# Three buffers for the split expert weights, and a reordered opening with bias, skip and rotations regrouped

**Profiler page.** How to read it: one execution, slowest core, us unless ns; L and a number is a source line. 1 busy time by engine, 2 the same in 40 slices (tenths; PEclk the granted TensorE clock), 3 DMA queues, 4 the chain that set the end, 5 groups by cost and what they waited for, 6 DMA issues and landing times. The chain is left out here.

```text
span 933.2 us, 13407 instructions
## 1 busy us (share of the span) xinstructions
PE 833.9 (89%) x4320; PEld 559.7 (60%) x4320; DVE 645.2 (69%) x1600; ACT 527.9 (57%) x1161; POOL 432.1 (46%) x454
## 2 busy tenths in 40 slices
PE   2977878988789999999999999999999976899887
PEld 1566666866655556556565565565655565677665
DVE  7686666756778776767766768767688474775666
ACT  4445344544466766665666666666666543454443
POOL 2532568867324333332433424333335242697765
PEclk9878989989999999999999999999999997998999
DMA  6001263264000000000000000000000301622301
GB/s 203 3 1 25 62 120 88 60 195 189 0 1 1 1 1 1 1 1 1 1 2 1 1 1 1 1 2 1 23 13 1 70 1 42 120 83 57 85 1 45
DMA packets 51140, 35.14 MB, mean 38 GB/s; under 512 B 2640, under 2 KB 48592, under 8 KB 51072
## 3 DMA queue, kind: packets, MB, share of 16 engines
q1 hardware_dynamic: 51072, 34.30, 14.0%
HBM read 33.04 MB, written 1.25 MB: 37 GB/s over the span
## 5 line engine op out<-in xcount | busy, mean ns | idle before, releaser
L1200 POOL TENSOR_SCALAR prob<-prob,inv_total 128x512 f32<-128x512 f32 x256 | 175.0, 697 | 309.7 <-DVE inv_total L967 309.7
L720 POOL TENSOR_TENSOR hid_lo<-hid,hid_hi 128x512 fp32r<-128x512 f32 x128 | 190.6, 1504 | 153.7 <-ACT hid_hi L543 151.6
L1106 ACT ACTIVATE prob<-prob,peak 128x512 f32<-128x512 f32 x256 | 185.9, 726 | 46.4 <-DVE peak L978 46.4
L978 DVE CUSTOM_DVE_ANT_0 prob<-bank,bias_band 128x512 f32<-128x512 f32 x256 | 166.5, 688 | 28.8 <-PE bank L870 22.9
L597 DVE TENSOR_TENSOR hid<-silu,bank 128x512 f32<-128x512 f32 x128 | 87.3, 684 | 107.2 <-PE bank L245 89.3
L536 ACT ACTIVATE silu<-bank 128x512 f32<-128x512 f32 x128 | 76.4, 598 | 123.3 <-PE bank L245 123.3
L243 PE MATMUL bank<-xT_hi,w_hi 128*128 128x512 f32 x256 | 110.9, 433 | 36.4 <-POOL w_lo L710 29.8
L899 PE MATMUL bank<-probT,v 128*64 128x512 f32 x512 | 137.4, 617 | 0.0
L881 PE MATMUL bank<-ident,prob 128*128 128x128 f32 x1024 | 134.3, 274 | 3.0 <-ACT probT L1112 1.8
L881 PEld LDWEIGHTS bank<-ident,prob 128*128 128x128 f32 x1024 | 118.1, 141 | 21.6 <-issue 5.4
L624 DVE TENSOR_TENSOR hid<-hid,gate_all 128x512 f32<-128x512 f32 x118 | 120.5, 1023 | 8.5 <-DMA gate_all<-gates 0.7
(11 more groups left out here) (156 smaller groups left out, 1269.9 us busy)
## 6 DMA issues: line engine op xcount, KB each, us to landing
gate_all<-gates SPq DMA_DIRECT2D x59, 256.0 KB, 5.6
bias_band<-bias_rows SPq DMA_DIRECT2D x16, 448.0 KB, 8.8
w_raw<-in_w_gate SPq DMA_DIRECT2D x16, 128.0 KB, 2.3
w_raw<-in_w_up SPq DMA_DIRECT2D x16, 128.0 KB, 2.4
w_raw<-in_w_down SPq DMA_DIRECT2D x16, 128.0 KB, 2.5
x_res<-in_x SPq DMA_DIRECT2D x4, 256.0 KB, 5.2
out<-x_res SPq DMA_DIRECT2D x4, 256.0 KB, 2.3
wqT<-in_WqT SPq DMA_DIRECT2D x1, 512.0 KB, 6.1
```

The lines of the kernel that those rows point to most:

```text
L720: nc.gpsimd.tensor_tensor(m["hid_lo"][:, pos % 2, half, :], m["hid"][:, pos % deep, half, :], m["hid_hi"][:, pos % 2, half, :].bitcast(F32 ...
L978: nc.vector.tensor_tensor_reduce(out=prob[:, buf, h, :], in0=bank[2 * (n % 2) + h][:, :], in1=row_bias, scale=-1.0, scalar=NEG_START, op0= ...
L1106: nc.scalar.activation(prob[:, buf, h, :], prob[:, buf, h, :], ACT.Exp, bias=peak[:, buf, h:h + 1], scale=-1.0, accum_out=total[:, buf, h: ...
L1200: nc.gpsimd.tensor_scalar(prob[:, buf, h, :], prob[:, buf, h, :], inv[:, buf, h:h + 1], 1.0, ALU.mult, ALU.mult).then_inc(a_n, 1)
```

**Starting point.**

| | before |
|---|---|
| median of 3 runs | 932.55 us (930.68 to 934.95) |
| the profiled execution's own time | 934.97 us |
| span of the profile | 933.2 us |
| mean granted TensorE clock | 0.952 |
| TensorE matmuls busy | 833.9 us, 89% |
| VectorE busy | 645.2 us, 69% |
| ScalarE busy | 527.9 us, 57% |
| GpSimd busy | 432.1 us, 46% |

**Computes.**

```python
...
dt = jnp.exp(log_dt)
mag = jnp.exp(-jnp.exp(log_Lam_real) * dt)
Lbar_r, Lbar_i = mag * jnp.cos(Lam_imag * dt), mag * jnp.sin(Lam_imag * dt)
# s[t] = Lbar * s[t-1] + dt * B x[t], complex, along the sequence
y = einsum(SR, C_real) - einsum(SI, C_imag) + D * x
ssm = y @ W_out.T + b_out
...
topk_vals, topk_idx = jax.lax.top_k(xt @ router_w.T, 2)
g = sigmoid(topk_vals); g = g / (g.sum(-1) + 1e-10)
for e in range(8):
    h = silu(xt @ w_gate[e]) * (xt @ w_up[e])
    out = out + ge[:, None] * (h @ w_down[e])
...
x = x + ssm(layernorm(x))
x = x + ffn(layernorm(x))
x = x + attention(layernorm(x))
x = x + ffn(layernorm(x))
```

**Modification.** The split weights get three buffers instead of two, used in turn, and the steps of a layer are numbered 0 to 31 with one table of their order. The pieces of a weight split (gate, up, down) are spread one per step from the steps in SPLIT_AT on. The hidden product keeps four buffers in all steps, where it had two in the later ones. In the opening the first layer norm of chunks 0 and 1 stands ahead of the angles on VectorE. The output bias and the skip term of the SSM are accumulated in PSUM by TensorE, by a product with a row of ones and by one with the scaled output weights, ahead of the state's own output. VectorE makes both rotations (cosine and sine) in one operation of twice the width, in each direction. Loads, casts, transposes and the first steps of both expert layers stand in another order.

```diff
-        bank = [ctx.enter_context(nc.psum_tensor(f"bank{i}", [P, BANK], F32)) for i in range(8)]
+        psum = ctx.enter_context(nc.psum_tensor("psum", [P, 8, BANK], F32))
+        bank = [psum[:, i, :] for i in range(8)]
...
-        times, ang, rnd, absang, cosT, sinT, uc, us = (slot(i) for i in range(8))
-        z, zc, zs = (slot(i, 2).rearrange("p (b s) -> p b s", b=2) for i in (8, 10, 12))
+        times, ang, rnd, absang, cosT, sinT = (slot(i) for i in range(6))
+        turn = slot(4, 2).rearrange("p (r s) -> p r s", r=2)
+        ut = slot(6, 2).rearrange("p (r s) -> p r s", r=2)
+        z = slot(8, 2).rearrange("p (b s) -> p b s", b=2)
+        zt = slot(10, 4).rearrange("p (b r s) -> p b r s", b=2, r=2)
...
-                "w_hi": place(w_hi, f"w_hi{k}", [P, 2, EW], F32R),
-                "w_lo": place(w_lo, f"w_lo{k}", [P, 2, EW], F32R),
+                "w_hi": [place(at, f"w_hi{k}{i}", [P, EW], F32R) for i, at in enumerate(w_hi)],
+                "w_lo": [place(at, f"w_lo{k}{i}", [P, EW], F32R) for i, at in enumerate(w_lo)],
...
-            expert_buffers(0, hid_hi=R(0), hid_lo=R(8), hid=R(16), silu=R(32), y_sum=R(36), w_hi=R(44), w_lo=R(50),
-                           w_raw=R(56), routing=R(62), gate_all=R(68)),
+            expert_buffers(0, hid_hi=R(0), hid_lo=R(8), hid=R(16), silu=R(32), y_sum=R(36),
+                           w_hi=[R(44), R(47), R(84)], w_lo=[R(50), R(53), R(41)], w_raw=R(56), routing=R(62),
+                           gate_all=R(68)),
             expert_buffers(1, hid_hi=QK_AT, hid_lo=QK_AT + H * P, hid=IN_BAND(40), silu=WV_AT, y_sum=R(0),
-                           w_hi=IN_BAND(6), w_lo=IN_BAND(12), w_raw=IN_BAND(0), routing=IN_BAND(18),
-                           gate_all=IN_BAND(24)),
+                           w_hi=[IN_BAND(6), IN_BAND(9), R(68)], w_lo=[IN_BAND(12), IN_BAND(15), R(71)],
+                           w_raw=IN_BAND(0), routing=IN_BAND(18), gate_all=IN_BAND(24)),
...
+        ORDER = [[(2 * i + par_, c) for i, pair in enumerate([first, BY_EXPERT, BY_EXPERT, BY_CHUNK]) for par_, c in pair]
+                 for first in (BY_CHUNK, LAST_CHUNK_LATE)]
+        assert HALF == 4 and all(len(set(o)) == len(o) == STEPS_K for o in ORDER)
+        FIRST = [[min(s for s in range(STEPS_K) if o[s][0] == e) for e in range(E)] for o in ORDER]
+        LAST = [[max(s for s in range(STEPS_K) if o[s][0] == e) for e in range(E)] for o in ORDER]
+        W_BUFS = 3
+        DEEP = 4
+        PIECES = [(0, FH), (FH, 2 * FH), (2 * FH, EW)]
+        SPLIT_AT = [[None, None, 3, 6, 10, 14, 18, 22], [None, None, 3, 7, 10, 14, 18, 22]]
+        def splits(k, s):
+            return [(e, s - SPLIT_AT[k][e]) for e in range(2, E) if 0 <= s - SPLIT_AT[k][e] < 3]
...
+        def gate_up(pe, k, s, half):
+            q, (e, c) = MOE[k], ORDER[k][s]
+            w_hi, w_lo = weights_of(k, e)
             tok = slice(c * BANK, (c + 1) * BANK)
-            if half == 0 and first_of(order, pos):
-                pe.wait_ge(q["wu"], 2 * i + par_ + 1)
-            if half == 0 and first and par_ == 0:
+            if half == 0 and s == FIRST[k][e]:
+                pe.wait_ge(q["wu"], e + 1)
+            if half == 0 and e == 0:
                 pe.wait_ge(LN[2 * k + 1]["lo"], c + 1)
-            if not (first and pos == 0):
+            if s > 0:
                 pe.wait_ge(q["mul"], 2 * s - 1 + half)
             for w, name in ((0, "g"), (1, "u")):
                 col = slice(w * FH + half * P, w * FH + (half + 1) * P)
-                three(pe, bank[2 * half + w][:, :], m["w_hi"][:, par_, col], m["w_lo"][:, par_, col], xh[:, tok],
+                three(pe, bank[2 * half + w][:, :], w_hi[:, col], w_lo[:, col], xh[:, tok],
                       xl[:, tok]).then_inc(q[name], 1)
...
+        def weight_high(act, k, e, piece):
             q, m = MOE[k], MEM[k]
             lo, hi = PIECES[piece]
-            act.wait_ge(q["ld0"] if par_ == 0 else q["ld1"], 48 * (i + ahead) + 48)
-            if not first:
-                if piece == 2:
-                    act.wait_ge(q["d"], 8 * (i + ahead) - (2 if par_ == 0 else 0))
-                elif par_ == 0:
-                    act.wait_ge(q["u"], 16 * (i + ahead) - 4)
+            act.wait_ge(q["ld0"] if e % 2 == 0 else q["ld1"], 48 * (e // 2) + 48)
+            if e >= W_BUFS:
+                if piece < 2:
+                    act.wait_ge(q["u"], 2 * LAST[k][e - W_BUFS] + 2)
                 else:
-                    act.wait_ge(q["u"], 16 * (i + ahead))
-            nc.scalar.copy(m["w_hi"][:, par_, lo:hi], m["w_raw"][:, par_, lo:hi]).then_inc(q["sp"], 1)
-        def scalar_step(act, k, i, pos, pieces, deep=2, deep_before=2):
-            s = 8 * i + pos
+                    act.wait_ge(q["d"], LAST[k][e - W_BUFS] + 1)
+            nc.scalar.copy(weights_of(k, e)[0][:, lo:hi], m["w_raw"][:, e % 2, lo:hi]).then_inc(q["sp"], 1)
...
+        def scalar_step(act, k, s):
             silu_of(act, k, s, 0)
-            high_of(act, k, s - 1, (pos - 1) % 8, 1, deep_before if pos == 0 else deep)
+            high_of(act, k, s - 1, 1)
             silu_of(act, k, s, 1)
-            high_of(act, k, s, pos, 0, deep)
-            for par_, ahead, piece in pieces.get(pos, ()):
-                weight_high(act, k, i, par_, ahead, piece)
+            high_of(act, k, s, 0)
+            for e, piece in splits(k, s):
+                weight_high(act, k, e, piece)
...
-        def load_weights(sp, k, e, i, par_, first=False):
+        def load_weights(sp, k, e):
             q, w_raw = MOE[k], MEM[k]["w_raw"]
-            if not first:
-                sp.wait_ge(q["wd"], 2 * i + par_ - 1)
-            ld = q["ld0"] if par_ == 0 else q["ld1"]
-            sp.dma_start(w_raw[:, par_, 0:FH], t["w_gate"][e]).then_inc(ld, 16)
-            sp.dma_start(w_raw[:, par_, FH:2 * FH], t["w_up"][e]).then_inc(ld, 16)
-            sp.dma_start(w_raw[:, par_, 2 * FH:EW].rearrange("p (m d) -> p m d", m=MT),
+            if e >= 2:
+                sp.wait_ge(q["wd"], e - 1)
+            ld = q["ld0"] if e % 2 == 0 else q["ld1"]
...
-        def pool_step(pool, k, i, pos, pieces, deep=2, first=False):
-            s = 8 * i + pos
-            low_of(pool, k, s, pos, 0, deep, first and pos < 2)
-            for par_, ahead, piece in pieces.get(pos, ()):
-                weight_low(pool, k, 2 * (i + ahead) + par_, par_, piece)
-            low_of(pool, k, s, pos, 1, deep, first and pos < 2)
+            nc.gpsimd.tensor_tensor(m["hid_lo"][:, s % 2, half, :], m["hid"][:, s % DEEP, half, :],
+                                    m["hid_hi"][:, s % 2, half, :].bitcast(F32), ALU.subtract).then_inc(q["hl"], 1)
         def experts_pool(pool, k):
-            for pos in range(8):
-                pool_step(pool, k, 0, pos, FIRST_PIECES, 4, True)
-            for i in range(1, HALF - 1):
-                for pos in range(8):
-                    pool_step(pool, k, i, pos, MIDDLE_PIECES)
-            for pos in range(8):
-                pool_step(pool, k, HALF - 1, pos, LAST_PIECES)
-        A_BANK = [7, 6, 7, 7]
+            for s in range(STEPS_K):
+                low_of(pool, k, s, 0)
+                for e, piece in splits(k, s):
+                    weight_low(pool, k, e, piece)
+                low_of(pool, k, s, 1)
...
             load_x(0)
+            load_x(1)
             sp.dma_start(times, t["times"][0:1, :].to_broadcast([P, S])).then_inc(ld_times, 16)
-            load_x(1)
             sp.dma_start(ident[:, :], t["ident"]).then_inc(ld_ident, 16)
             sp.dma_start(par[:, :], t["ssm_par"]).then_inc(ld_par, 16)
+            sp.dma_start(wqT[:, :, :], t["WqT"].rearrange("(g p) d -> p g d", p=P)).then_inc(ld_wq, 16)
             load_x(2)
             load_x(3)
-            sp.dma_start(iota8[:, :], t["iota8"][0:1, :].to_broadcast([P, E])).then_inc(ld_attn, 16)
-            for dst, src in ((oh[:, :], t["onehot"]), (table[:, :], t["table"]),
-                             (wqT[:, :, :], t["WqT"].rearrange("(g p) d -> p g d", p=P)),
-                             (wkT[:, :, :], t["WkT"].rearrange("(g p) d -> p g d", p=P)),
-                             (wv[:, :], t["Wv"]),
-                             (wo[:, :, :], t["Wo"].rearrange("(g p) d -> p g d", p=P))):
-                sp.dma_start(dst, src).then_inc(ld_attn, 16)
-            for e in range(2):
-                load_weights(sp, 0, e, 0, e, True)
-            sp.wait_ge(s_ev, 2)
+            sp.dma_start(wkT[:, :, :], t["WkT"].rearrange("(g p) d -> p g d", p=P)).then_inc(ld_wk, 16)
+            load_weights(sp, 0, 0)
+            sp.dma_start(oh[:, :], t["onehot"]).then_inc(ld_bias, 16)
+            sp.dma_start(table[:, :], t["table"]).then_inc(ld_bias, 16)
+            sp.dma_start(wv[:, :], t["Wv"]).then_inc(ld_wv, 16)
+            load_weights(sp, 0, 1)
+            sp.dma_start(wo[:, :, :], t["Wo"].rearrange("(g p) d -> p g d", p=P)).then_inc(ld_late, 16)
```

(263 more changed lines are left out.)

416 lines of the change are left out of this document (170 added, 246 removed).

**Forecast.** TensorE was taken to set the pace in the expert loops, with waits and a lower clock, and the opening to matter too. Sum: 932.5 - 27 (loops) - 12 (opening) = 893 us, range 880 to 912.

**Outcome.** Faster: a run takes 6.0% less time than it did.

The changed kernel takes 876.1 us (median of 4 runs, 875.05 to 877.98), against 932.46 us for the kernel before (4 runs). The ratio is 0.9396, 95% interval 0.9368 to 0.9424. The forecast was 893 us with a range of 880 to 912, so the direction was right and the gain of 56 us was well above the forecast 39.5.

A forecast was written before the change was run, and what follows sets the result against it.

The forecast's parts named there:

- the loops' term: Expert loops of both expert layers: fewer waits for low weight parts and less low clock, 27 us credited of 44.
- the busy GpSimd: Expert loops: the change removes no GpSimd work, busy 45 of 60 us before and 45 of about 52 after.
- the reason given: Expert loops: three weight buffers with a split piece in three of four steps remove most waits, part of the low clock.
- the strongest way to slower: Expert loops and opening: GpSimd limits every step, clock stays low, first products wait for VectorE; about 940 us, slower 0.03.
- The opening: Before the first expert product: second norm's scaling 16 us earlier, near 42 us, part given back; 12 us credited.

**Why the gain was larger than forecast.**

**The main cause.** Most of the gain comes from where the weight splits stand in the lists of ScalarE and GpSimd. With the splits put back at their old steps the kernel took 920.2 us with three weight buffers and 919.5 us with two, against 876.1 us as changed: 45 and 46 of the 56 us by the ratios to before. With three buffers and the old places, but all pieces of the even experts 2, 4 and 6 and the last two of expert 7 one step earlier, it took 878.6 us. The waits of TensorE for low weight parts were 29.8 us before and 28.0 us with three buffers at the old places; in the changed kernel there were none, and in the one moved by a step 1.0 us.

**The mechanism.** In the kernel before, the up piece of an even expert was split in the step just ahead of the expert's first product. GpSimd took it up behind the second low hidden part of the step before and the first of its own. In the case read in the trace, its high part was cast by 838.74 us, two hidden low parts ran from 837.11 to 840.6, the piece from 840.58 to 841.30, and TensorE started at 841.36 after 3.36 us idle. The Trainium skill says the same of these lists (PSUM — Partial Sum Buffer, section Engine vs sequencer instructions): "ScalarE/VectorE/GpSimdE queues are strict FIFO." The trace agrees, by the 1.84 us between the end of the cast and the start of the piece. After this wait the matmuls took 0.63 us instead of 0.40, at the lower clock level (granted clock 0.50 from 841.4 to 845.0 us). One step of lead is 4.2 us, and at the old places the longest of these waits was 4.1 us with three buffers, so moving the pieces by one step was enough. Every run moved ScalarE's casts and GpSimd's pieces together, so how the gain divides between the two lists stays open.

**The step that failed: the size of the loops' term.** The forecast found that the 213 matmuls of a 60 us window in the expert loops need 49 us at the full clock, a loss of 11 us per window and 44 us in all, and credited only 27 of them. The share that it kept back, for layer ends and routing, came from no row, and the busy GpSimd, its other ground for caution, held nothing back that the runs show. What the splits' places are worth was measured as 45 us, about the whole of the loss. In the steady steps TensorE now makes 260 matmuls in 60 us instead of 213, and steps 8 to 28 of the two layers took 84.6 and 83.6 us instead of 101.8 and 101.3, a gain of 34.9 us. In steps 0 to 8 the late split of expert 2 cost 3.6 and 3.8 us more, as the kernel with two buffers and the old places shows. With the full 44 us the forecast's own sum would have been 932.5 - 44 - 12 = 876.5 us.

**A second fault, in the reason given.** The forecast named the three buffers together with the spread pieces as what removes the waits. The third buffer alone removed nothing (920.2 us). With two buffers and earlier splits wherever these permit, the kernel took 885.2 us, and TensorE waited for low weight parts only at the start of expert 2, 7.5 us in two waits. The first pair of experts is worked by chunk: expert 0's last product is in step 5 of the first layer and step 6 of the second, and expert 2 starts in step 8, so that with two buffers its pieces can't be made much sooner. This kernel is about 9.5 us behind the changed one (ratios 0.9498 and 0.9396), which is what the third buffer adds to early places. The deeper hidden buffers have no part that can be seen: with two of them from step 8 on the kernel took 877.2 us.

**GpSimd as the limit, the strongest way to slower.** It didn't come, though it was nearer than forecast. The forecast put GpSimd at 45 of about 52 us; it was busy 58 of 60 us, and TensorE waited for it for 1.1 us in the two expert layers. A piece takes it 1.2 us: steps with one followed each other at about 4.35 us on GpSimd, against TensorE's 4.2, and behind the step without one it was idle for 0.2 to 0.3 us, so it had caught up.

**The opening.** The forecast credited 12 us and the first hidden product came 11.5 us earlier (67.5 to 56.0 us); the size of this term was right. Its working was right in part: the scaling of the second norm came 13.2 us earlier, at 45.0 us, where the forecast had 16 us and a time near 42 us, and only 1.7 us of it was given back by the first hidden product, where the forecast had 4 us. Two misses offset each other, and that the sum came out so near was luck. With VectorE's order alone put back (angles ahead of the norms, the fourth state step ahead of the second norm) the kernel took 885.9 us, 9.5 us more, and the first hidden product came at 65.3 us. So this gain needs the order of VectorE's list: without it only 2.2 of the 11.5 us are left. TensorE's turn of the normalized rows waited 8.5 us in that kernel. Whether the order would be enough by itself, no run shows. In the kernel before, VectorE also stood idle for 6.76 us until TensorE had the first chunk's SSM output, and that kernel had the old order on TensorE, the bias and half of the backward rotation on GpSimd:

```profile
39.17 0.69 DVE L1590 TENSOR_TENSOR x_res<-bank,x_res 128x512 f32<-128x512 f32 x1 [6.76 <-PE bank L1281]
```

**What stays open.** Steps 0 to 8 of the second expert layer became 13.6 us shorter (60.8 to 47.2). With the old split places and two buffers 9.8 us of this stayed, while the stretch ahead of it, from step 28 of the first layer on, was 6.0 us longer than before. So the reordered begin of that layer seems to have moved work ahead and gained little on balance; no kernel undoes it by itself. In the changed kernel TensorE is busy 1.9 us longer over that stretch (503.2 against 501.3 us), and some of this is the clock: two dips to the lower level, from about 535 and 691 us, have no counterpart in the kernel before, which in turn has one at 269 to 274 us that the changed kernel lacks. The dip from 535 us follows an idle stretch of 1.97 us, the wait for a normalized row:

```profile
534.59 0.63 PE L316 MATMUL psum<-ident,x_norm 128*128 128x128 f32 x4 [1.97 <-DVE x_norm L300]
...
536.00:540.00 4.00, 4.00 (x16) 1.60 (x15) 1.79 (x4) 1.74 (x5) 1.36 (x2) 0.67 0.01 4
```

The kernel before has a like wait of 1.7 us at the same place in attention (566 to 569 us), and its granted clock stayed at 1.00. Why one pause is followed by the lower clock and the other isn't, no run settles.

**What to carry to other kernels.**

When an engine waits for a small piece of work, look first at where that piece stands in the list of the engine that makes it, and how many steps of lead it has, before buying a buffer: one step of lead gave about 42 us here with three buffers (ratios 0.9878 and 0.9423), earlier places with two buffers gave 37 us (0.9894 and 0.9498), and the third buffer alone none. Where idle stretches are followed by a lower TensorE clock, count matmuls in a window against the full-clock spacing, and credit the whole loss of a steady loop unless a row names what would keep it. A helper engine at 97% busy still needn't be the limit, if its lead over the consumer covers the uneven steps.

**What the runs showed of the hardware.**

The addition in VectorE's rotation, with both operands in SBUF, took 2.5 to 2.7 us twice and 0.69 us in the other two steps. The timelines of VectorE and GpSimd in the opening of the changed kernel:

```profile
20.80 2.53 DVE L1545 TENSOR_TENSOR bias_band<-bias_band 128x512 f32<-128x512 f32 x1
27.02 2.73 DVE L1545 TENSOR_TENSOR bias_band<-bias_band 128x512 f32<-128x512 f32 x1
34.19 0.69 DVE L1545 TENSOR_TENSOR bias_band<-bias_band 128x512 f32<-128x512 f32 x1
```

```profile
20.43 2.37 POOL L1473 TENSOR_TENSOR qk_lo<-qk_f,qk_hi 128x1024 fp32r<-128x1024 f32 x1 [9.08 <-ACT qk_f L1383]
26.85 2.35 POOL L1473 TENSOR_TENSOR qk_lo<-qk_f,qk_hi 128x1024 fp32r<-128x1024 f32 x1 [4.06 <-ACT qk_f L1383]
```

The two long ones end at 23.33 and 29.75 us, each some 0.5 us behind the end of GpSimd's subtraction (22.80 and 29.20). The Trainium skill (SBUF — State Buffer, section SBUF: two separate sides) describes the port pair that the two engines share as an exclusive lock held for a whole instruction; the trace agrees, by these ends. Together they took 3.9 us more than two additions of 0.69 us (1.84 and 2.04 us), ahead of the second norm. The kernel before had such collisions too, further on: the same addition took 1.83 us and a small step of the second norm 2.28 us, where its like takes 0.17 us, each ending beside a subtraction of GpSimd (45.98 to 48.34 and 54.01 to 56.37 us):

```profile
47.05 1.83 DVE L1575 TENSOR_TENSOR bias_band<-bias_band 128x512 f32<-128x512 f32 x1
...
54.11 2.28 DVE L273 SCALAR_TENSOR_TENSOR ln_newton<-ln_rstd 128x8 f32<-128x8 f32 x1
```

What the collisions cost in time in either kernel, no run shows.
